# 16-head cross attention: scores of even and odd heads issued in pairs, work ordered by half batches

### What does this kernel compute?

```python
B, SQ, _ = x.shape                       # 32, 128, 128
xn = _layernorm(x, ln_gamma, ln_beta)
q = (xn @ w_q).reshape(B, SQ, 16, 64)    # w_q 128 x 1024
kv = context @ w_kv                      # w_kv 128 x 2048
k, v = jnp.split(kv, 2, axis=-1)
k = k.reshape(B, SK, 16, 64)
v = v.reshape(B, SK, 16, 64)
scores = jnp.einsum('bqhd,bkhd->bhqk', q * SCALE, k)
attn = jax.nn.softmax(scores, axis=-1)
out = jnp.einsum('bhqk,bkhd->bqhd', attn, v).reshape(B, SQ, 1024)
out = out @ w_out + b_out
return out * jnp.tanh(gate[0])
```

### What was edited?

A batch now has two ticks (half batches of eight heads) in place of four. The scores of a half are issued with even and odd heads in turn, on partitions 0 to 63 and 64 to 127, into banks 2 and 3. All evacuations of queries and keys are on VectorE, in both banks; of the values, bank 0 is evacuated by VectorE and bank 1 by ScalarE. The query projection is in the first half and the key projection in the second. Within a half, TensorE does the value projection or the output projection last. The tile of the scaled heads has two buffers, and the lags of all stages are new.

```diff
-    NH, HD, NQ, HQ = 16, 64, 4, 4
+    NH, HD, HQ = 16, 64, 4
-        headsT = m.sb("headsT", 2, HQ * P)
+        headsT = m.sb("headsT", 2, 2, HQ * P)
@@ TensorE
-                def scores(u, d, g):
-                    k, b = quad(u, g), g % 2
-                    if g == 0:
-                        pe.wait_ge(s["qe"], 2 * u + 2)
-                        pe.wait_ge(s["ke"], 2 * u + 2)
-                    wait(pe, s["exped"], k - 1)
-                    for i in range(HQ):
-                        c, r = 4 * (g // 2) + i, slice(HD * (g % 2), HD * (g % 2) + HD)
-                        mm = T.matmul(R.bank[2 + b][:, i * P:(i + 1) * P], qT[r, d, c, :], kT[r, d, c, :],
-                                      start=True, stop=True)
-                    mm.then_inc(s["scores"], 1)
+                def scores(u, d, h):
+                    if h == 0:
+                        pe.wait_ge(s["qk_out"], 4 * u + 4)
+                    wait(pe, s["exped"], quad(u, h))
+                    for i in range(HQ):
+                        c = 4 * h + i
+                        for odd in range(2):
+                            r = slice(HD * odd, HD * odd + HD)
+                            mm = T.matmul(R.bank[2 + odd][:, i * P:(i + 1) * P], qT[r, d, c, :], kT[r, d, c, :],
+                                          start=True, stop=True)
+                            if i == HQ - 1:
+                                mm.then_inc(s["scores"], 1)
+                def project(part):
+                    def fn(u, d, h):
...
+                        for half in range(2):
+                            if part == 0:
+                                wait(pe, s["qk_out"], 4 * u - 1 + half)
+                            else:
+                                pe.wait_ge(s["qk_out"], 4 * u + 1 + half)
+                                wait(pe, s[f"v_out{half}"], u)
...
+                def project_v(u, d, h):
+                    pe.wait_ge(s["halves"], u + 1)
+                    for half in range(2):
+                        queries = 4 * u + 5 + half
+                        pe.wait_ge(s["qk_out"], min(queries, 4 * B) if isinstance(u, int) else queries)
...
-                run_ticks(pe, B, NQ, [
-                    (lambda u, d, g: norm.transpose(pe, u, d), Y + 3, 3), (scores, S),
-                    (project(0), 0, 0), (project(1), 0, 1), (project_v, 3, 3), (turn_prob, S + 3),
-                    (project_out, Y, 3), (values(0), S + 5, 1), (values(1), S + 6, 3)])
+                run_ticks(pe, B, 2, [
+                    (scores, 2), (lambda u, d, h: norm.transpose(pe, u, d), 8, 1), (project(0), 0, 0),
+                    (project(1), 0, 1), (turn_prob, 3), (values, 4), (project_v, 2, 0), (project_out, 6, 1)])
@@ VectorE
                 def evac(part):
-                    def fn(u, d, g):
-                        dve.wait_ge(s["k"], 2 * u + part + 1)
+                    def fn(u, d, h):
                         wait(dve, s["scores"], 4 * u - 4)
-                        dst = (qT, kT)[part][:, d, 4:8, :].rearrange("p c t -> p (c t)")
-                        if part == 0:
-                            V.tensor_scalar(dst, R.bank[1][:, :], scale, None, ALU.mult).then_inc(s["ke"], 1)
-                        else:
-                            V.tensor_copy(dst, R.bank[1][:, :]).then_inc(s["ke"], 1)
+                        for half in range(2):
+                            dve.wait_ge(s[f"qk{half}"], 2 * u + part + 1)
+                            dst = (qT, kT)[part][:, d, 4 * half:4 * half + 4, :].rearrange("p c t -> p (c t)")
+                            if part == 0:
+                                V.tensor_scalar(dst, R.bank[half][:, :], scale, None, ALU.mult) \
+                                    .then_inc(s["qk_out"], 1)
+                            else:
+                                V.tensor_copy(dst, R.bank[half][:, :]).then_inc(s["qk_out"], 1)
...
-                run_ticks(dve, B, NQ, [
-                    (evac(0), 1, 0), (evac(1), 1, 1), (evac_v, 4, 3), (row_max, S), (invert, S + 1),
-                    (split_context, 1, 3), (residual, Y + 1, 3),
-                    (lambda u, d, g: norm.normalise(dve, u, d), Y + 2, 3)])
+                run_ticks(dve, B, 2, [
+                    (evac_v, 3, 0), (row_max, 2), (evac(0), 0, 0), (evac(1), 0, 1), (residual, 7, 1),
+                    (split_context, 0, 1), (invert, 2), (lambda u, d, h: norm.normalise(dve, u, d), 7, 1)])
@@ GpSimd
-                run_ticks(pool, B, NQ, [(scale_prob, S + 1), (lambda u, d, g: norm.root(pool, u, d), Y + 1, 3)])
+                run_ticks(pool, B, 2, [(lambda u, d, h: norm.root(pool, u, d), 7, 1), (scale_prob, 2)])
@@ ScalarE
-                def evac(part):
-                    def fn(u, d, g):
-                        act.wait_ge(s["q"], 2 * u + part + 1)
-                        wait(act, s["scores"], 4 * u - 4)
-                        dst = (qT, kT)[part][:, d, 0:4, :].rearrange("p c t -> p (c t)")
-                        nc.scalar.activation(dst, R.bank[0][:, :], ACT.Identity, scale=scale if part == 0 else 1.0) \
-                            .then_inc(s["qe"], 1)
-                    return fn
-                run_ticks(act, B, NQ, [
-                    (lambda u, d, g: norm.store(act, u, d), Y + 3, 3), (evac(0), 1, 0), (evac(1), 1, 1),
-                    (evac_v, 4, 3), (copy_heads(0), S + 6, 1), (copy_heads(1), S + 7, 3), (exp, S),
-                    (copy_prob, S + 4)])
+                run_ticks(act, B, 2, [
+                    (evac_v, 3, 0), (exp(0), 2), (lambda u, d, h: norm.store(act, u, d), 8, 1), (exp(1), 2),
+                    (copy_prob, 3), (copy_heads, 4)])
```

More of the change, by code:

```diff
@@ L1163, in phase_l1_xattn @@
 def phase_l1_xattn(nc, R, A):
-    NH, HD, NQ, HQ = 16, 64, 4, 4
+    NH, HD, HQ = 16, 64, 4
     scale = 64 ** -0.5
-    S = 4
-    Y = S + 8
-    C = NH * HD // P
     W = R.w["l1"]
@@ L1174, in phase_l1_xattn @@
         ct_half = [m.sb(f"ct_{h}", 2, P, dt=F32R) for h in ("high", "low")]
-        qT, kT = m.sb("qT", 2, C, P), m.sb("kT", 2, C, P)
+        qT, kT = m.sb("qT", 2, 8, P), m.sb("kT", 2, 8, P)
         vals = m.sb("vals", 2, NH, HD)
         neg_max, den, rden = m.sb("neg_max", 2, HQ), m.sb("den", 2, HQ), m.sb("rden", 2, HQ)
-        prob, probT = m.sb("prob", NQ, HQ * P), m.sb("probT", 2, 2, HQ * P)
-        headsT = m.sb("headsT", 2, HQ * P)
+        prob, probT = m.sb("prob", 2, 2, HQ * P), m.sb("probT", 2, 2, HQ * P)
@@ L1180, in phase_l1_xattn, with quad @@
+        headsT = m.sb("headsT", 2, 2, HQ * P)
         t_res = m.sb("t_res", 2, D)
-        names = ("q k v0 v1 qe ke ve0 ve1 scores maxed exped recip scaled ptr ptc pv headsT y res_link bias half halves gate").split()
+        names = ("qk0 qk1 qk_out v0 v1 v_out0 v_out1 scores maxed exped recip scaled ptr ptc pv headsT y res_link bias "
+                 "half halves gate").split()
         s = {n: m.sem(n) for n in names}
[L1184 to L1189, removed]
+        def quad(u, h, odd=0):
+            return u * 4 + 2 * h + odd
@@ L1191, in phase_l1_xattn @@
         with nc.Block() as block:
-            @block.gpsimd
-            def _(pool):
-                def scale_prob(u, d, g):
-                    k, b = quad(u, g), g % 2
-                    pool.wait_ge(s["recip"], k + 1)
-                    p3 = prob[:, g, :].rearrange("p (h t) -> p h t", h=HQ)
-                    nc.gpsimd.tensor_tensor(p3, p3, bcast_last(rden[:, b, :], P), ALU.mult).then_inc(s["scaled"], 1)
-                run_ticks(pool, B, NQ, [(scale_prob, S + 1), (lambda u, d, g: norm.root(pool, u, d), Y + 1, 3)])
+            @block.tensor
@@ new lines, in _, with turn_prob, values, project_out @@
+            def _(pe):
+                T = nc.tensor
+                def scores(u, d, h):
[12 more added lines that the diff above has]
+                    def fn(u, d, h):
+                        w = W["q"] if part == 0 else W["kv"]
+                        rhs = row(R.XNT if part == 0 else R.ctxT, u)
+                        for half in range(2):
[4 more added lines that the diff above has]
+                                wait(pe, s[f"v_out{half}"], u)
+                            for i in range(4):
+                                c = 4 * half + i
+                                mm = T.matmul(R.bank[half][:, i * P:(i + 1) * P], w[:, c * P:(c + 1) * P], rhs,
+                                              start=True, stop=True)
+                            mm.then_inc(s[f"qk{half}"], 1)
+                    return fn
+                def project_v(u, d, h):
[3 more added lines that the diff above has]
+                        pe.wait_ge(s["qk_out"], min(queries, 4 * B) if isinstance(u, int) else queries)
+                        for n, (i, j) in enumerate(((0, 0), (0, 1), (1, 0))):
+                            mm = T.matmul(R.bank[half][:, :], ct_half[i][:, d, :],
+                                          R.v_half[j][:, 512 * half:512 * half + 512], start=n == 0, stop=n == 2)
```

(153 more changed lines are left out.)

### What did one profiled run look like?

One profiled execution on the slowest core, in us unless ns is written; L12 is line 12 of the kernel. 1 busy time (PEld: TensorE's weight loads), 2 busy tenths in 40 slices (PEclk: granted clock), 3 DMA queues, 4 the chain that ended last, 5 costly groups with the idle time before them and its releaser, 6 DMA issues. The chain is left out here.

```text
span 2569.9 us, 51198 instructions
## 1 busy us (share of the span) xinstructions
PE 2303.3 (90%) x14795; PEld 1897.6 (74%) x14795; DVE 1382.3 (54%) x4646; ACT 1321.9 (51%) x3932; POOL 755.0 (29%) x857
## 2 busy tenths in 40 slices
PE   5785699999999699999979999958997999995899
PEld 5453488888888599999957777747884666664788
DVE  3687844444444344444434444457774666655665
ACT  0562166666666244444436666623444777772344
POOL 4685422222222000000024444420115455452000
PEclk9999999999999699999979999968997999996899
DMA  6331100000000000000000000000000000000000
GB/s 235 87 90 40 46 2 1 0 0 0 0 0 0 1 1 1 2 0 1 0 4 7 6 5 6 5 1 1 0 0 7 6 6 5 6 4 1 8 12 13
DMA packets 42901, 39.20 MB, mean 15 GB/s; under 512 B 6448, under 2 KB 36544, under 8 KB 42304
## 3 DMA queue, kind: packets, MB, share of 16 engines
q1 hardware_dynamic: 42816, 38.19, 4.8%
HBM read 36.01 MB, written 2.16 MB: 15 GB/s over the span
## 5 line engine op out<-in xcount | busy, mean ns | idle before, releaser
L1124 ACT ACTIVATE a_prob<-bank,a_neg_max 128x128 f32<-128x128 f32 x1024 | 293.2, 382 | 23.7 <-DVE a_neg_max L861 23.5
L861 DVE TENSOR_REDUCE a_neg_max<-bank 128x4 f32<-128x512 f32 x256 | 176.3, 689 | 230.1 <-PE bank L1002 140.7
L1034 PE MATMUL bank<-a_vals,a_probT 128*128 128x144 f32 x2048 | 296.0, 288 | 0.0
L1479 ACT ACTIVATE mlp_h<-bank,f_b 128x512 f32<-128x512 f32 x256 | 176.0, 688 | 231.6 <-PE bank L1450 231.6
L1450 PEld LDWEIGHTS bank<-f_w,mlp_h 128*128 128x128 f32 x2048 | 268.5, 191 | 22.4
L1450 PE MATMUL bank<-f_w,mlp_h 128*128 128x128 f32 x2048 | 270.1, 275 | 0.0
L1034 PEld LDWEIGHTS bank<-a_vals,a_probT 128*128 128x128 f32 x2048 | 268.2, 192 | 0.0
L1199 POOL TENSOR_TENSOR a_prob<-a_prob,a_rden 128x512 f32<-128x512 f32 x128 | 133.7, 1044 | 329.3 <-DVE a_rden L1245 329.3
L1133 ACT ACTIVATE a_probT<-bank 128x512 f32<-128x512 f32 x256 | 154.9, 605 | 143.8 <-PE bank L1016 143.8
L172 POOL TENSOR_TENSOR mlp_ln_rstd<-mlp_ln_var,minus_half 128x1 f32<-128x1 f32 x64 | 37.4, 584 | 624.4 <-DVE mlp_ln_var L167 624.4
L1371 ACT ACTIVATE a_prob<-bank,a_neg_max 128x128 f32<-128x128 f32 x512 | 182.0, 377 | 72.0 <-DVE a_rden L1245 43.2
(11 more groups left out here) (323 smaller groups left out, 5179.3 us busy)
## 6 DMA issues: line engine op xcount, KB each, us to landing
m_mb<-running_max_rows SPq DMA_DIRECT2D x32, 256.0 KB, 3.3
f_w<-in_f_w SPq DMA_DIRECT2D x2, 2048.0 KB
f_w<-in_experts SPq DMA_DIRECT2D x64, 64.0 KB, 1.8
a_ct<-in_ctxT SPq DMA_DIRECT2D x64, 64.0 KB, 1.9
X<-in_x SPq DMA_DIRECT2D x4, 512.0 KB, 5.3
ctxT<-in_ctxT SPq DMA_DIRECT2D x1, 2048.0 KB, 10.3
m_ct<-in_ctxT SPq DMA_DIRECT2D x32, 64.0 KB, 1.9
m_cn<-in_ctx SPq DMA_DIRECT2D x32, 64.0 KB, 1.9
```

What stands on the lines that cost most here:

```text
L861: V.tensor_reduce(neg_max[:, b, :], sc, AX.X, ALU.max, negate=True).then_inc(s["maxed"], 1)
L1034: mm = T.matmul(out, probT[:, b, i * P:(i + 1) * P], vals[:, d, own_at:own_at + WIDE_ROW], start=wide or h == 0, stop=wide or h == NH - 1)
L1124: ins = nc.scalar.activation(prob[:, b, i * P:(i + 1) * P], R.bank[2 + b][:, i * P:(i + 1) * P], ACT.Exp, bias=neg_max[:, b, i:i + 1])
L1479: nc.scalar.activation(h[:, g % 2, :], R.bank[g % 2][:, :], ACT.Gelu, bias=W["b1"][:, g:g + 1]) \
```

### How long did it take before?

| | us |
|---|---|
| median of 3 runs | 2567.12 |
| lowest, highest | 2564.72, 2567.85 |
| profiled execution, its own time | 2571.66 |
| its span in the trace | 2569.9 |
| TensorE matmul busy in the span | 2303.3 (90%) |
| VectorE busy | 1382.3 (54%) |
| ScalarE busy | 1321.9 (51%) |
| GpSimd busy | 755.0 (29%) |
| mean granted TensorE clock | 0.955 of full |

### Faster or slower?

| | before | after |
|---|---|---|
| median, us | 2566.34 (4 runs) | 2478.47 (4 runs) |
| lowest, highest, us | 2564.72, 2567.85 | 2475.83, 2481.45 |
| first and last start of a score matmul, us of the span | 330.0, 841.5 | 328.9, 752.8 |

The account below looks back on a forecast made before the run. TensorE was taken to bound the 16-head attention; 2.2 us from scores, 0.5 from a wait and 0.2 from switches made 2.9 us a batch, 93 us over 32, less a few for the drain: 2477 us, range 2450 to 2535.

Parts of the forecast that it names:

- TensorE bounds the phase, at 16.43 us a batch: 16-head attention: TensorE is busy 97.03 of 100 us, against 64.63 for ScalarE and 46.86 for VectorE; a batch lasts 16.43 us.
- The scores run at the rate of the value products: Scores, alternating between row halves and banks: four stretches of 1.08 us become two of about 1.05, saving 2.2 us a batch.
- The wait for the evacuated queries goes, 0.5 us: TensorE's wait for the query evacuation, 8.9 us in 18 batches or 0.5 us each, should go.
- the prediction's reason: For the query wait of 0.5 us going: the projection of the keys now comes a half batch later.
- Fewer switches between kinds of work, another 0.2 us: TensorE's order in a batch: fewer switches between kinds of work give perhaps 0.2 us.
- the sum of 2.9 us and 93 us: Total gain: 2.9 us of a 16.43 us batch, a period near 13.5 us, and 93 us over 32 batches.
- A longer drain takes a few us back: Set against the 93 us over 32 batches: a drain that is a little longer takes a few us back.
- VectorE and ScalarE fit: Other engines in a batch: VectorE rises from 7.7 to 9.1 us of 13.5; ScalarE, at 10.6, loses two evacuations.
- The loop from scores through the exponentials to the next scores: Scores, two row maxima, eight exponentials, next scores: about 5.5 us for a half batch of 6.7 us.
- If the halves did not overlap, about 2545 us: Scores' row halves do not overlap: only the waits go, about 0.7 us a batch, and the time is near 2545 us.
- The way to a slower kernel: TensorE waits about 1 us for VectorE at four bank hand-overs; 4 us exceed the gain, about 2600 us; chance of slower 0.06.

### Why the prediction held

The main cause of the measured outcome is that scores of even and odd heads, issued in turn, use the two row halves of TensorE's array at the same time. A group of 16 score instructions takes 1.09 us to the next work, and two groups of 8 took 1.09 us each before. With both parities put on the same row half and all else as changed, the group took 1.98 us and the kernel was 54.6 us slower (2533.08 against 2478.47 us), although the banks still alternated. So of the 2.73 us by which a batch became shorter (16.43 to 13.70 us), the overlap is 2 x (1.98 - 1.09) = 1.78 in the scores themselves, and 1.66 in the period, as without the overlap other work took 0.12 less. The rest of the 2.73 us is 0.39 for two larger groups in place of four (3.96 against 4.35 us on one half) and 0.56 for a wait that went.

The Trainium skill, TensorE: Matmul & The Clock Gate, section "The mechanism" of Part 3, has weight loads overlap with matmuls in flight only when their row groups differ. The traces agree that the halves matter: the 16 weight loads of a group (PEld) were busy for 0.97 us with the halves in turn, the first row below, and for 1.86 us with all on one half, the second. They do not bear out the word only: on one half too the trace has the loads busy for 1.86 of the 1.98 us, while it has matmuls of the same half in flight. How the gain divides between the loads and the matmuls, no run separates.

```profile
602.92 0.97 PEld L1199 LDWEIGHTS bank<-a_kT,a_qT 64*128 64x128 f32 x16 [0.36 <-issue]
...
606.20 1.86 PEld L1199 LDWEIGHTS bank<-a_kT,a_qT 64*128 64x128 f32 x16 [0.36 <-issue]
```

Point by point:

- **TensorE bounds the phase, at 16.43 us a batch.** Right. After the change it is still the bound: 100.00 us busy in 100, no wait for another engine in the batch shown.
- **The scores run at the rate of the value products, which alternate between column halves, and save 2.2 us.** Right, 2.17. The value products have 16 instructions in a row of 1.09 us, and the scores now have 16 in 1.16. That was a reading across from column halves to row halves, and it is the run with both parities on one row half (1.98 us for 16 instructions) that shows that it was for the right reason.
- **The wait for the evacuated queries goes, 0.5 us.** Right, 0.56 us counted by starts. It did not go because VectorE evacuates: with bank 0 evacuated by ScalarE again the period stayed at 13.70 us (2482.39 against 2478.47 us, intervals overlapping). That leaves the new order, the prediction's reason, and the second tile for the heads, which no run separates for this wait. In the kernel before, ScalarE waited 3.35 us for the output product ahead of its copy of the heads, worked without a gap from there to the evacuation of the queries, and TensorE went on at 603.88 us, when that was done:

```profile
598.89 0.60 ACT L1386 ACTIVATE a_headsT<-bank 128x512 f32<-128x512 f32 x1 [3.35 <-PE bank L1337]
...
603.08 0.66 ACT L1355 ACTIVATE a_qT<-bank 128x512 f32<-128x512 f32 x1
```

  The second tile without the pairing was not tried; with the pairing, in the old order, it left a wait of 1.19 us for the queries.
- **Fewer switches between kinds of work, another 0.2 us.** This step failed: it was counted twice. On one half, 16 score instructions take 1.98 us and 8 take 1.09, so a further one costs 0.11 us and each group 0.20 us on top. Fewer groups thus do save, 0.39 us, but that lies inside the 2.2 us, which already went from start to start. All work other than scores takes 11.52 us in both: the transposes gained 0.15 us, the value projection lost 0.07 and the output product 0.10. So the sum of 2.9 us and 93 us was too large, against 2.73 and 87.9 measured.
- **A longer drain takes a few us back.** Not seen: 32 x 2.73 = 87.4 us is the whole difference. The prediction of 2477 us was this near to 2478.47 because these two small terms, one too much and one too little, nearly cancelled; that part was luck.
- **VectorE and ScalarE fit.** Right: 8.8 us for VectorE (9.1 forecast) and 9.3 for ScalarE. The loop from scores through the exponentials to the next scores was put at 5.5 us of a half batch. This row of the kernel after, for the group of scores at 610.08 us, shows the copy that ScalarE starts once the eight exponentials are done:

```profile
615.00 1.12 ACT L1371 ACTIVATE a_probT<-bank 128x512 f32<-128x512 f32 x2
```

  The exponentials are done 4.92 us after the scores began, sooner than the 5.5 forecast, and the next scores begin at 616.63 us, 1.6 us later.
- **If the halves did not overlap, about 2545 us.** The run with both parities on one row half gave 2533.08, so this price was 12 us too high: without the overlap the rest of the change is still worth 35 us. Its period was 15.36 us, 1.07 below the 16.43 of the kernel before and not 0.7 below: 0.39 for the larger groups, 0.56 for the wait, and 0.12 less for other work.
- **The way to a slower kernel: TensorE waits for VectorE where banks 0 and 1 change hands.** It did not happen: TensorE waited for no engine in the batch shown. The danger lay elsewhere. The pairing alone, in the old order, took 2594.03 us, slower than before by a ratio of 1.0099. There four of the exponentials stood behind ScalarE's copy of the heads, which waited for the output product; a pair needs both score banks free at once, and TensorE waited 2.14 us a batch for it. With a second tile for the heads it took 2524.02 us. So the second tile, a line of the diff for which the prediction had no term, is what lets the pairing pay at all in the old order (70 us between the two runs). The order by half batches, with its lags, adds the rest: a period of 13.70 in place of 14.97 us.

Having the value projection and the output product last in a half is worth 0.60 us a batch, about 19 us: with both ahead of the transposes, the kernel took 2499.04 us, a period of 14.30 us in place of 13.70, as the output product then waited for ScalarE to store the normalised activations. That the second tile is needed in the new order as well was not tried.

### What carries over to other kernels?

Matmuls with a contraction of 64 can share TensorE's array if neighbours in program order use opposite row halves. Here they also wrote to different banks; one bank for both was not tried. The timeline shows it as twice the instructions in the same time (16 in 1.09 us, and 8 before), with the same time for each. Issuing them in groups, four on one half and then four on the other, gave up more than half of it: 1.64 us for the 16 instructions, against 1.09 in turn and 1.98 on one half. A pair needs both of the banks that it writes free at the same moment, so look first at what stands in front of the slower reader in its own engine's program order, and give a second buffer to what waits there. Which engine evacuated a bank did not matter in this kernel once TensorE had other work before it needed that bank again.

### What did the runs show of the hardware that was not expected?

**Halves overlap where they meet.** Four even heads and then four odd ones, which never alternate but once, took 1.64 us and not the 1.98 us of one half. Six instructions fell into a stretch of 0.1 us around the change of half, against 3 at the start and the end of the group and 8 where the halves take turns.

**A falling clock hid in waits.** In the run with the pairing alone in the old order, TensorE waited 2.14 and 1.19 us in each batch of 17.15 us, and from about 588 us on the granted clock fell. Its busy time had not changed before: from 452 us it was 13.67 us in every stretch of 17.00. The rows give the stretch, its us, busy us and instructions of PE, PEld, DVE, ACT and POOL, and the granted clock, third from the end:

```profile
571.00:588.00 17.00, 13.67 (x137) 12.03 (x135) 7.63 (x23) 10.51 (x43) 4.72 (x5) 1.00 0.00 0
588.00:605.00 17.00, 14.86 (x133) 13.35 (x131) 7.62 (x23) 10.32 (x42) 4.72 (x5) 0.90 0.00 0
```

The query projection, 16 instructions, then took 3.62 us from 614.21 us on, against 2.05 us in the kernel before.

Part of a batch thus ran at the lower of the two levels (1.2 GHz of 2.4), and yet the period only went from 17.15 us to 630.50 - 613.12 = 17.38 us, since the slower projection fell into the time in which TensorE had waited for the evacuated queries.

**The same VectorE operation takes three times as long in another place.** Groups by line of the kernel before, 450 to 750 us (busy us, mean ns of one), the low half of the context and the normalisation:

```profile
L1230 DVE TENSOR_TENSOR a_ct_low<-ctxT,a_ct_high 128x128 fp32r<-128x128 f32 x19 | 19.6, 1029 | 0.8
...
L181 DVE TENSOR_SCALAR a_ln_xn<-X,a_ln_mean_var,a_ln_rstd 128x128 f32 x18 | 5.7, 317 | 0.0
```

and of the kernel after:

```profile
L181 DVE TENSOR_SCALAR a_ln_xn<-X,a_ln_mean_var,a_ln_rstd 128x128 f32 x22 | 21.6, 981 | 11.7 <-POOL a_ln_rstd L172 11.7
...
L1305 DVE TENSOR_TENSOR a_ct_low<-ctxT,a_ct_high 128x128 fp32r<-128x128 f32 x22 | 6.3, 286 | 0.9
```

The one fell from 1029 to 286 ns, the other rose from 317 to 981. In the kernel before, the first ran from 601.44 to 602.45 us while GpSimd's scaling ran from 601.26 to 602.30; in the kernel after, the second ran from 602.43 to 603.41 us while GpSimd's ran from 602.29. Each is slow where it starts while an operation of GpSimd is under way. Meeting it is not enough: the fast normalisation of the kernel before ran from 605.24 to 605.56 us, and GpSimd's scaling began at 605.40. No run isolated this, and no wait of TensorE for it shows in the batches read here.
